# Attention's output moved by DMA with its dimensions on partitions, and mixing that reads it so

## What was changed

The output of a half group is copied from o_ps to o_sb, as before, and is then moved by eight DMAs on SyncE's queue: four take the 16 output dimensions of a head, four the 16 rows of sums, to the 64 partitions of o_num and o_den that belong to the group. Two groups fill 128 partitions; one reciprocal (128x512) and one product (128x512) then write AN with dimensions on partitions. The transposes of the output in the ring, the copies after them and the divisions for each half group are gone. V is kept 16 wide, and the ones are set once in the three v_cur buffers. Mixing reads AN without transposing it: ScalarE makes the high part and GpSimd the low part; the normalised rows are written straight into AN; the logits have two banks; the loops of mixing are written out. The router's weights are loaded in attention by ScalarE's queue. SyncE's queue has a new order: the first shift goes after the first stack of keys and queries, ahead of the others, and in every group the late shift goes ahead of the next stacks. The last half group's division is done in mixing. Later phases reuse o_sb, o_num and o_den for buffers that they had of their own.

```diff
+def invert_sums(nc, dve, r, two, tc):
+
+    dve.wait_ge(r.o_moved[tc], 2 * G * 16 * 2 * (two + 1))
+    return nc.vector.reciprocal(r.o_den[:, tc], r.o_den[:, tc])
+
+
+def scale_output(nc, r, two, tc):
+
+    b, k = two // KT, two % KT
+    return nc.gpsimd.tensor_tensor(
+        r.AN[:, b * TB + tc * (CH // P):b * TB + (tc + 1) * (CH // P), k * P:(k + 1) * P],
+        r.o_num[:, tc].rearrange("p (n t) -> p n t", t=P), r.o_den[:, tc].rearrange("p (n t) -> p n t", t=P), ALU.mult)
...
-    TURN_O0 = COPY_O0 + 1
     COPY_O1 = LAG
-    TURN_O1 = COPY_O1 + 1
+    DIVIDE_0 = COPY_O0 + 4
+    DIVIDE_1 = COPY_O1 + 4
     TURN_LATE = 1
-    TURN_EARLY = TURN_O0 + 1
+    TURN_EARLY = COPY_O0 + 2
...
-            for g in range(1, NBUF):
-                sp.wait_ge(s["padded"], 4 * g + 1)
-                load_k(g)
-                load_q(g, 0)
-                load_q(g, 1)
+                                     f32(shiftT[half][2 * HALF_TB * j:2 * HALF_TB * (j + 1), part])).then_inc(
+                                         shift_in[half][g % NBUF], 16)
+
+            def move_o(g, tc):
+                sp.wait_ge(s["o_read"], 2 * g + tc + 1)
+                if g >= 2:
+                    sp.wait_ge(s["divided"], 2 * (g // 2 - 1) + tc + 1)
+                rows = slice(G * DH * (g % 2), G * DH * (g % 2 + 1))
+                for part, dst in enumerate((r.o_num, r.o_den)):
+                    for h in range(G):
+                        row = 2 * DH * h + DH * part
+                        sp.dma_start(dst[rows.start + DH * h:rows.start + DH * (h + 1), tc],
+                                     r.o_sb[row:row + DH, tc]).then_inc(r.o_moved[tc], 16)
+
+            sp.wait_ge(s["padded"], 5)
+            load_k(1)
+            load_q(1, 0)
             send_shift(0, 0)
-
+            load_q(1, 1)
+            sp.wait_ge(s["padded"], 9)
+            load_k(2)
+            load_q(2, 0)
             for g in range(NG):
                 send_shift(g, 1)
+                if g == 0:
+                    load_q(2, 1)
+                else:
+                    if g + NBUF - 1 < NG:
+                        sp.wait_ge(s["scored"], 2 * NU * g)
+                        load_k(g + NBUF - 1)
+                        load_q(g + NBUF - 1, 1)
+                    move_o(g - 1, 1)
                 if g + NBUF < NG:
                     sp.wait_ge(s["scored"], 2 * NU * g + 2 * (LAST0 + 1))
                     load_q(g + NBUF, 0)
+                move_o(g, 0)
                 if g + 1 < NG:
                     send_shift(g + 1, 0)
-                if g + NBUF < NG:
-                    sp.wait_ge(s["scored"], 2 * NU * (g + 1))
-                    load_k(g + NBUF)
-                    load_q(g + NBUF, 1)
+            move_o(NG - 1, 1)
...
-            def normalise(g, tc):
-                pool.wait_ge(s["rden_done"], 2 * g + tc + 1)
+                nc.gpsimd.tensor_copy(v[g % NBUF][:, :, 0:DH], r.V[:, g // HKV * TB:(g // HKV + 1) * TB, g % HKV]).then_inc(s["v_ready"], 1)
+
+            def scale(two, tc):
+                pool.wait_ge(s["inverted"], 2 * two + tc + 1)
                 pool.sem_inc(s["mask_go"], 1)
-                nc.gpsimd.tensor_tensor(
-                    r.AN[:, g // HKV * TB + tc * HALF_TB:g // HKV * TB + (tc + 1) * HALF_TB,
-                         g % HKV * (G * DH):(g % HKV + 1) * (G * DH)].rearrange("p n (h c) -> p n h c", c=DH),
-                    o_turned[tc][:].rearrange("p (n h c) -> p n h c", h=G, c=2 * DH)[:, :, :, 0:DH],
-                    rden[tc][:].rearrange("p n (h a) -> p n h a", a=1).broadcast_to([P, HALF_TB, G, DH]),
-                    ALU.mult).then_inc(s["normalised"], 1)
-
-            pool.wait_ge(s["padded"], 4 * (NBUF - 1) + 1)
+                scale_output(nc, r, two, tc).then_inc(s["divided"], 1)
+
+            pool.wait_ge(s["padded"], 4 * (NBUF - 1) + 1 + NBUF)
             take_v(0)
...
-                    if u == LAST0 and g > 0:
-                        normalise(g - 1, 1)
-                    if u == TURN_EARLY + 1:
-                        normalise(g, 0)
-            normalise(NG - 1, 1)
+                    if u == LAST0 and g % 2 == 0 and g > 0:
+                        scale(g // 2 - 1, 1)
+                    if u == NU - 1 and g % 2 == 1:
+                        scale(g // 2, 0)
...
-                    act.wait_ge(s["filled"], slots["turn_o", g - 1, tc] + 1)
-                nc.scalar.copy(o_sb[:, tc], o_ps[:]).then_inc(s["o_read"], 1)
-
-            def take_o(g, tc):
-                slot = slots["turn_o", g, tc]
-                act.wait_ge(s["filled"], slot + 1)
-                if g > 0:
-                    act.wait_ge(s["normalised"], 2 * (g - 1) + tc + 1)
-                nc.scalar.copy(o_turned[tc][:], m_ps[slot % BANKS][:]).then_inc(s["o_taken"], 1)
...
                     for what in near[g, u]:
                         take(what)
-                    if u == TURN_O1 + 1 and g > 0:
-                        invert(g - 1, 1)
-                    if u == TURN_O0 + 1:
-                        invert(g, 0)
+                    for two, tc in divides(g, u):
+                        invert_sums(nc, dve, r, two, tc).then_inc(s["inverted"], 1)
                     for what in turns[g, u]:
                         take(what)
-            invert(NG - 1, 1)
...
-            def turn_o(g, tc):
-                slot = slots["turn_o", g, tc]
-                pe.wait_ge(s["o_read"], 2 * g + tc + 1)
-                bank_free(slot)
-                for j in range(HALF_TB):
-                    last = nc.tensor.transpose(m_ps[slot % BANKS][:, j * P:(j + 1) * P], o_sb[:, tc, j * P:(j + 1) * P], r.ident[:])
-                last.then_inc(s["filled"], 1)
...
-            def stage(n, par):
-                if not (isinstance(n, int) and n < STAGED):
-                    pool.wait_ge(s["a_turned"], n - STAGED + 1)
-                    pool.sem_inc(s["copy_go"], 1)
-                nc.gpsimd.tensor_copy(an[:, par], r.AN[:, n]).then_inc(s["an_ready"], 1)
-
-            def keep(n, par):
-                pool.wait_ge(s["xn_ready"], n + 1)
-                pool.sem_inc(s["copy_go"], 1)
-                nc.gpsimd.tensor_copy(r.AN[:, n], xn[:, par]).then_inc(s["xn_kept"], 1)
-
-            for n in range(STAGED):
-                stage(n, n)
-
-            def step(n, k, par):
-                if not isinstance(n, int) or n + STAGED < NB:
-                    stage(n + STAGED, par)
-                keep(n, par % 2)
-            blocks(pool, NB, step, STAGED, STAGED, STAGED)
+            for n in range(NB):
+                par = n % 2
+                if n == 1:
+                    pool.wait_ge(s["inverted"], 1)
+                    pool.sem_inc(s["low_go"], 1)
+                    scale_output(nc, r, LAST, 1).then_inc(s["divided"], 1)
+                whole(pool, n)
+                pool.wait_ge(s["ahi_ready"], n + 1)
+                if n >= 2:
+                    pool.wait_ge(s["mixed"], n - 1)
+                pool.sem_inc(s["low_go"], 1)
+                nc.gpsimd.tensor_tensor(aT_l[par][:], r.AN[:, n], f32(aT_h[par][:]), ALU.subtract).then_inc(s["alo_ready"], 1)
...
+            def high_a(n):
+                whole(act, n)
+                if n >= 2:
                     act.wait_ge(s["mixed"], n - 1)
-                nc.scalar.copy(aT_h[par][:], tiles(a_turn[par][:])).then_inc(s["ahi_ready"], 1)
-
-            def root(n, par):
+                nc.scalar.copy(aT_h[n % 2][:], r.AN[:, n]).then_inc(s["ahi_ready"], 1)
...
-            def turn_a(n, staged):
-                par = staged % 2
-                pe.wait_ge(s["an_ready"], n + 1)
-                if not (isinstance(n, int) and n < 2):
-                    pe.wait_ge(s["alo_ready"], n - 1)
-                for k in range(KT):
-                    last = nc.tensor.transpose(a_turn[par][:, k * P:(k + 1) * P], an[:, staged, k * P:(k + 1) * P], r.ident[:])
-                last.then_inc(s["a_turned"], 1)
-
-            def mix(n, par):
+            def mix(n):
+                par = n % 2
                 pe.wait_ge(s["alo_ready"], n + 1)
-                if not (isinstance(n, int) and n < 2):
+                if n >= 2:
                     pe.wait_ge(s["added"], n - 1)
                 for k in range(KT):
-                    last = split_matmuls(nc, o_ps[par][:], (aT_h[par][:, k], aT_l[par][:, k]), (w.o_h[:, k], w.o_l[:, k]), k)
+                    of = slice(k * P, (k + 1) * P)
+                    last = split_matmuls(nc, o_ps[par][:], (aT_h[par][:, of], aT_l[par][:, of]), (w.o_h[:, k], w.o_l[:, k]), k)
                 last.then_inc(s["mixed"], 1)
...
-            def turn_x(n, par):
+            def turn_x(n):
                 pe.wait_ge(s["xn_ready"], n + 1)
-                if not (isinstance(n, int) and n < 2):
+                if n >= 2:
                     pe.wait_ge(s["xlo_ready"], n - 1)
                 for k in range(KT):
```

(124 more changed lines are left out.)

110 lines of the change are left out of this document (34 added, 76 removed).

## The program it belongs to

```python
scores = jnp.einsum('bkgtd,bksd->bkgts', Qh, Kh) / jnp.sqrt(jnp.float32(dh))
scores = jnp.where(causal[None, None, None], scores, -jnp.inf)
attn = jax.nn.softmax(scores, axis=-1)
out = jnp.einsum('bkgts,bksd->bkgtd', attn, Vh)
out = out.reshape(B, H, Ts, dh).transpose(0, 2, 1, 3).reshape(Bs, Ts, C)
return out @ Wo
...
x = x + _L0_attn_ref(xn, ...) + _L0_ffn_ref(xn, ...)
xn = _layernorm(x, axis=-1)
x = x + _L1_attn_ref(xn, ...) + _L1_ffn_ref(xn, ...)
...
logits = xt @ router_w + router_b
```

## Where the time went without the edit

| | before |
|---|---|
| time, median of 3 runs | 1289.56 us (1287.33 to 1292.62) |
| the profiled execution | 1288.77 us, its span 1287.0 us, granted clock 0.93 |
| busy: TensorE, VectorE, ScalarE, GpSimd | 1109.4, 808.5, 582.1, 463.3 us |
| first and last start of a copy of attention's output | 244.4 and 713.1 us |
| TensorE's transposes of that output, x128 | 272 to 475 ns each |
| copies out of the ring after them, x32 | 0.58 us each |
| first scores of attention | 217.10 us |
| first product with Wo | 722.12 us |

### Its profile

One profiled execution on the slowest core, in us unless ns is written; L12 is line 12 of the kernel. 1 busy time (PEld: TensorE's weight loads), 2 busy tenths in 40 slices (PEclk: granted clock), 3 DMA queues, 4 the chain that ended last, 5 costly groups with the idle time before them and its releaser, 6 DMA issues. The chain is left out here.

```text
span 1287.0 us, 21899 instructions
## 1 busy us (share of the span) xinstructions
PE 1109.4 (86%) x7594; PEld 791.0 (61%) x7594; DVE 808.5 (63%) x1364; ACT 582.1 (45%) x895; POOL 463.3 (36%) x579
## 2 busy tenths in 40 slices
PE   3799964999999999999998789689878589999797
PEld 2688852454454555545543577578777478888685
DVE  1566643788887777778874376365521167767576
ACT  1222201566666666666777233243333255555311
POOL 3343431122222222222221331111345478787663
PEclk9899975899999999989999799689999699999898
DMA  9122242011111111111000000400000489999545
GB/s 271 33 83 81 82 123 73 15 42 44 50 44 45 40 41 44 43 46 40 28 3 2 26 1 1 142 1 1 1 1 2 161 279 320 318 304 330 175 130 196
DMA packets 90009, 117.76 MB, mean 92 GB/s; under 512 B 25755, under 2 KB 51483, under 8 KB 89926
## 3 DMA queue, kind: packets, MB, share of 16 engines
q1 hardware_dynamic: 78646, 89.58, 21.7%
q0 software_dynamic: 8544, 24.67, 6.6%
q10 hardware_dynamic: 2736, 2.43, 0.7%
HBM read 80.44 MB, written 35.18 MB: 90 GB/s over the span
## 5 line engine op out<-in xcount | busy, mean ns | idle before, releaser
L724 DVE TENSOR_REDUCE negmax<-m_ps 128x1 f32<-128x512 f32 (+3 forms) x608 | 368.5, 655 | 123.3 <-PE m_ps L810 83.7
L706 ACT ACTIVATE probs<-s_ps 128x1024 f32<-128x1024 f32 (+3 forms) x384 | 289.6, 809 | 145.0 <-PE s_ps L824 141.5
L800 PE MATMUL m_ps<-k_stack,q_stack 64*128 64x512 f32 (+3 forms) x768 | 219.3, 433 | 27.6 <-DVE negmax L724 16.2
L800 PEld LDWEIGHTS m_ps<-k_stack,q_stack 64*128 64x128 f32 x768 | 105.3, 193 | 167.7 <-DVE negmax L724 133.5
L656 POOL TENSOR_SCALAR_AFFINE_SELECT probs<-probs 128x512 f32<-128x512 f32 x128 | 81.2, 634 | 351.8 <-ACT probs L706 351.8
L838 PE MATMUL o_ps<-probs,v_cur 128*32 128x512 f32 (+3 forms) x1536 | 169.5, 514 | 0.7 <-ACT o_sb L670 0.3
L824 PE MATMUL s_ps<-q_stack,k_stack 64*128 64x512 f32 (+3 forms) x768 | 131.2, 378 | 24.4 <-DMA q_stack<-shiftT_l 19.7
L1468 PE MATMUL bo_ps<-vb,gate 128*128 128x128 f32 x576 | 92.4, 302 | 19.9 <-POOL gate L1245 12.0
L824 PEld LDWEIGHTS s_ps<-q_stack,k_stack 64*128 64x128 f32 x768 | 77.7, 192 | 42.3 <-DMA q_stack<-shiftT_l 20.9
L1468 PEld LDWEIGHTS bo_ps<-vb,gate 128*128 128x128 f32 x576 | 83.7, 213 | 30.8 <-issue 14.0
L1266 ACT ACTIVATE gate<-bs_ps 128x512 f32<-128x512 f32 (+1 forms) x96 | 46.7, 490 | 114.1 <-PE bs_ps L1454 113.8
(11 more groups left out here) (267 smaller groups left out, 2435.1 us busy)
## 6 DMA issues: line engine op xcount, KB each, us to landing
AN<-in_ew_dram SPq DMA_DIRECT2D x93, 256.0 KB, 4.8
slot_y<-y_out SPq DMA_DIRECT2D x31, 512.0 KB, 5.5
q_stack<-qk_turned SPq DMA_DIRECT2D x192, 64.0 KB, 2.3
k_stack<-qk_turned SPq DMA_DIRECT2D x96, 64.0 KB, 2.3
qk_turned<-qkT_h SPq DMA_DIRECT2D x16, 320.0 KB, 2.6
qk_turned<-qkT_l SPq DMA_DIRECT2D x16, 320.0 KB, 3.1
Y<-in_X_dram SPq DMA_DIRECT2D x4, 1024.0 KB, 11.9
x_rows<-AN SPq DMA_DIRECT2D x1, 4096.0 KB, 13.2
```

The lines of the kernel that those rows point to most:

```text
L706: nc.scalar.activation(probs[u % 3][:, 2 * hp:2 * hp + 2, off:], s_ps[hp][:, :, off:], ACT.Exp).then_inc(s["exped"], 1)
L724: nc.vector.tensor_reduce(out, wide, AX.X, ALU.max, negate=True).then_inc(s["drained"], 1)
L800: last[j] = nc.tensor.matmul(m_ps[(slot + j) % BANKS][:, i * w:(i + 1) * w], qs[par][TILE * j:TILE * (j + 1), tb // HALF_TB, hp, tb % HALF ...
```

## Timing with the edit

Change in run time: +5.7%.

The changed kernel took 1362.57 us (median of 4 runs, 1359.39 to 1365.03) against 1288.44 us before (4 runs beside it): a ratio of 1.0569, with a 95% interval of 1.0534 to 1.0604. It is 74 us slower. The profiled execution has a span of 1363.3 us, against 1287.0 us, at a granted clock of 0.89 against 0.93.

A forecast was written before the change was run, and what follows sets the result against it. Steady attention was taken as held by TensorE and VectorE alternating on the ring, with SyncE's fuller queue limiting the gain. The sum was 1289.6 - 13 - 15 - 1 - 8 + 10, about 1263 us, range 1238 to 1291.

The forecast's parts named there:

- the queue's loop: Steady attention: SyncE's queue from one group's first scores to the next takes 30.3 to 33.7 us with 16 added issues.
- 0.8 us a group: Loss taken for the 12 middle groups of attention, each gaining nothing or losing up to 3.4 us; 10 us in all.
- low end: Shortest SyncE loop forecast for a group in attention: 30.3 us, with each of two sets of moves at 3.6 us.
- VectorE's term: Attention: VectorE's reciprocals wait for the same moves as the queue's loop; no size of its own was given.
- The strongest way to end slower: Middle groups of attention: moves cost 0.66 us each, VectorE's waits add to the loop, 48 us lost, about 1301 us.
- What the ring gives back: Steady attention: two transposes and the gaps before them go, 2.8 us a group, whole only in the last three (8 us).
- The first scores: Start of attention: TensorE's 17.6 us stand until the first shift lands shrinks as stacks go after it; 13 us off.
- mixing: Mixing's 16 blocks: transposes and most of the logits' bank wait go, partly replaced by waiting for GpSimd's low part; 15 us off.
- the way from attention to mixing: Between attention and mixing: the router's load (5.2 us) gives way to the tail of moves, worth 1 us.

The follow-up runs named there:

- the wait alone: Changed kernel with VectorE's wait for the moves kept in attention, but its reciprocal there cut from 512 to 16 columns: 1320.77 us, ratio 1.0264.
- the reciprocal alone: Changed kernel with attention's 128x512 reciprocals on other data, waiting for no move; GpSimd waits and multiplies with the sums as they are: 1315.63 us.

## Afterwards

### Why the prediction was wrong

The prediction was 1263 us (1238 to 1291), faster by over 0.5% with a chance of 0.72; the kernel took 1362.57 us, 74 us more than before.

**The main cause** is how attention's output is divided now. It has two parts, both in attention, where a group went from 31.0 to 37.2 us.

The first part is SyncE's one queue, which issues in program order. It got sixteen moves of output and sums a group, eight of them ahead of the early "shift", the small transfer of maxima that the next group's scores wait for. The second part is on VectorE, which empties the ring of three banks that TensorE fills with scores for the maxima: it now waits for the moves and takes a 128x512 reciprocal of 3.35 us, and empties no bank meanwhile.

With VectorE's waits and reciprocals taken out of attention, the kernel took 1321.14 us, 41 us less than the changed one. With two moves of eight besides, it took 1234.82 us, 86 us less again. With all moves, but the early shift issued ahead of the first half group's, it took 1266.04 us, so 55 of the 86 us are the order in the queue. Together the two parts are 128 us, the distance from 1234.82 to 1362.57 us.

How much belongs to each depends on which is taken out first, since each hides in the other's idle time. With two moves of eight and VectorE's part kept the kernel took 1304.33 us: VectorE's part is worth 69.5 us there, and the moves 58 us. In the changed kernel itself TensorE hardly waits for a shift (5.0 us in all of attention); there the queue shows as VectorE's waits for moves that land late. The order of the queue was tried only without VectorE's part, so what it alone would win in the changed kernel is open.

**Two steps failed. The first: the queue's loop was seen, and 0.8 us a group taken for it.** The prediction worked the loop out as 30.3 to 33.7 us, next to a group of 30.3 us, and chose near its low end, 10 us in all. With VectorE's part taken out, so that the queue alone is left, three loops in a row from early shift to early shift measured 35.2, 35.8 and 34.5 us, and a group over all of attention 34.7 us, 3.7 us over before. That kernel's 1321.14 us are 58 us over the forecast and already outside the range. In the first of the three loops, 4.9 us longer than the low end, the sixteen moves took 11.2 us where the low end had 7.2: they cost 0.61 us each, as a copy between buffers on chip did before the change, not the 0.44 us of a load, and one set of eight took 6.2 us in place of 5.0. Another 0.9 us lie between the early shift's landing and the late shift's readiness, 6.3 us in place of 5.4. In the next loop this took 7.2 us, at a lower granted clock: 89 matmuls took 13 us at a clock of 0.53 behind one wait for the shift, and 10 us at 0.86 behind the other. Windows of that kernel (us, busy time by engine, clock):

```profile
386.00:396.00 10.00, 9.75 (x89) 5.78 (x89) 6.69 (x13) 5.93 (x10) 2.54 (x4) 0.86 0.04 11
421.00:434.00 13.00, 13.00 (x89) 7.69 (x89) 6.58 (x12) 5.93 (x10) 2.54 (x4) 0.53 0.11 28
```

**The second: VectorE's term was left out.** The prediction said that "VectorE's reciprocals wait for the same moves" and let that wait overlap the queue's; the length of the reciprocal stood in no term and had no reason for being left out. It is 3352 ns for 128x512, 53.6 us for 16 of them, and with the waits it cost 41 us. The trace of before could have told it: its reciprocal of 128x16 took 242 ns and that of 128x1 164 ns, 5.2 ns a column. By those, an estimate for 512 columns is about 2.8 us, 45 us in all, on the engine that the prediction itself had as one of the two that set a group's pace. Sixteen reciprocals replace 32, but each output row's one sum had become 16 copies of it, so VectorE's time in them went from 7.8 to 53.6 us. The Trainium skill (VectorE: DVE Perf Modes, section First, the fixed hardware budget) says that the reciprocal is an iterated divide with a repeat count of 8, and names no time for it. The trace agrees in kind: (3353 - 242) / 496 = 6.3 ns a column, against 1.3 ns for a reduction (680 ns for 512).

**The strongest way to end slower had the right direction, and only half of the mechanism.** It had moves of 0.66 us each, VectorE's waits added to the queue's loop, 4 us lost in each middle group, and the kernel at 1301 us. The queue alone gave 1321 us. The waits added nothing by themselves: with them kept and the reciprocals cut to 16 columns the kernel took 1320.77 us. It took the reciprocals behind them, which that case did not count either. The forecast's range ended at 1291 us, below even this case and 72 us below the measured time.

**What the ring gives back was not reached.** Without the output's transposes a group was to be 2.8 us shorter. In the kernel with VectorE's part out and two moves of eight it is 29.6 us against 31.0 us, 1.4 us shorter. That kernel still has four more issues a group, and no run takes out the transposes alone, so the 2.8 us are not disproved.

**The other terms held, or nearly.** The first scores came 16.4 us earlier (13 forecast), mixing is 10.7 us shorter (15 forecast), and the way from attention to mixing is 0.6 us shorter (1 forecast). In mixing the wait of the logits for their bank and the transposes went as forecast; only 2.7 us of waits for GpSimd's slower low part lie in that stretch, and what else kept it from 15 us was not parted. These 28 us are won in the changed kernel too, and hidden under the loss.

### What to carry to other kernels

When work is moved onto an engine that paces a ring, price it by its shape from a row of the same operation (columns times ns a column), not by the number of instructions: half as many reciprocals, each 32 times as wide, took 54 us of VectorE in place of 8. A queue that issues in program order is an engine of its own: write its loop out, with waits, take the price of each issue from a row of the same kind of transfer, and put the transfer that the next stage waits for ahead of the ones that nobody needs yet, which was worth 55 us here once VectorE was free. And take two suspects out both singly and together: here the wait alone and the reciprocal alone cost nothing on top of the full queue, and their pair 41 us.

### What the runs showed of the hardware that was not expected

- A reciprocal on VectorE costs 6.3 ns a column (242 ns for 128x16, 3353 ns for 128x512), about five times a reduction of the same width (680 ns).
- A DMA of 32 KB between two buffers on chip occupies SyncE's queue for 0.61 us, against 0.46 us for a 64 KB load from DRAM, though its landing is quicker (1.9 us against 2.3 us). Copies on chip of 8 KB (the zero rows) and of 4 KB (one DMA of a shift) take 0.60 and 0.63 us. So it is the number and kind of DMAs that fill the queue here, not their bytes: DMA engines were busy 19% of the time in attention of the changed kernel. The Trainium skill (DMA: Bandwidth & Descriptors, section Rules for kernel authors) says that spreading DMAs over issuing engines only saves the sequencer's issue time. That issue time was what ran out here; no run tried another engine's queue.
- The granted clock of TensorE falls with the stands on the ring: 0.98 in attention before, 0.87 in the changed kernel, 0.99 with VectorE's part out and two moves of eight. In the changed kernel TensorE stood 8.94 us for VectorE, and from 379 to 386 us the clock was 0.50, the lower of its two levels (1.2 of 2.4 GHz); from 388 us on it was 1.00 again. Behind a wait of 5.85 us, in the kernel with VectorE's part out, it was 0.53 for the next 13 us; behind one of 5.38 us in the same kernel 0.86 for the next 10 us. So what a stand costs in clock varies a good deal between stands of about the same length.
